# The weights of the first choices applied on ScalarE in a mixture-of-experts combination

**Profile.** One profiled execution on the slowest core, in us unless ns is written; L12 is line 12 of the kernel. 1 busy time (PEld: TensorE's weight loads), 2 busy tenths in 40 slices (PEclk: granted clock), 3 DMA queues, 4 the chain that ended last, 5 costly groups with the idle time before them and its releaser, 6 DMA issues.

```text
span 1768.5 us, 49365 instructions
## 1 busy us (share of the span) xinstructions
PE 1635.5 (92%) x19353; PEld 1169.0 (66%) x19353; DVE 990.8 (56%) x2079; ACT 978.9 (55%) x1851; POOL 830.3 (47%) x906
## 2 busy tenths in 40 slices
PE   7899999999998999999999799888889999999996
PEld 5444444444446999998778566555557999986664
DVE  6687798777773222222999677444443222227775
ACT  5666566666664444444555565555545444446664
POOL 7233587777773554544022101655653555542332
PEclk9999999999999999999999899999999999999999
DMA  9900003000004777775343100111112232314332
GB/s 350 376 2 2 10 29 94 29 24 29 29 26 122 232 222 225 224 225 152 97 142 90 51 3 9 38 40 36 38 37 72 85 97 82 97 56 112 98 98 68
DMA packets 172420, 170.02 MB, mean 96 GB/s; under 512 B 20800, under 2 KB 139584, under 8 KB 169248
## 3 DMA queue, kind: packets, MB, share of 16 engines
q1 hardware_dynamic: 151440, 128.76, 24.1%
q0 software_dynamic: 16832, 34.64, 5.7%
q10 hardware_dynamic: 3920, 3.46, 0.7%
HBM read 97.16 MB, written 69.63 MB: 94 GB/s over the span
## 4 chain that ended last, share of the span: by engine, by line
PE 83%; issue 5%; DVE 5%; ACT 3%; DMA 2%; SPq 1%; POOL 0%; another core or an unknown queue 0%; ACTq 0%; DVEq 0%; POOLq 0%
PE ps L1787 13%; PE ps L1778 12%; PE ps L1581 12%; PE ps L1605 5%; PE ps L1543 4%; PE ps L1737 4%; PE ps L1672 4%; PE ps L1741 4%; PE ps L1709 4%; PE ps L1826 3%; PE ps L1814 3%; PE ps L1544 3%; PE ps L1718 2%; ACT s_PX L850 2%; PE ps L1676 2%
## 5 line engine op out<-in xcount | busy, mean ns | idle before, releaser
L594 POOL DMA_INDIRECT xd<-s_XN,s_slots x256 | 251.0, 980 | 132.8 <-issue 56.7
L784 ACT ACTIVATE s_S<-ps 128x1024 f32<-128x1024 f32 x192 | 196.7, 1025 | 179.2 <-PE ps L1581 176.6
L1444 DVE TENSOR_TENSOR s_PP<-ps,s_S 128x1024 f32<-128x1024 f32 x192 | 234.8, 1223 | 100.0 <-PE ps L1581 71.6
L1581 PE MATMUL ps<-s_QM,s_KK 32*128 32x512 f32 x1536 | 222.6, 645 | 37.8 <-issue 31.7
L850 ACT ACTIVATE s_PX<-ps,s_scl 128x1024 f32<-128x1024 f32 x128 | 135.7, 1111 | 204.6 <-PE ps L1718 204.6
L1294 DVE TENSOR_REDUCE s_RS<-ps 128x8 f32<-128x1024 f32 x128 | 150.6, 1218 | 145.7 <-PE ps L1676 129.4
L627 POOL TENSOR_SCALAR_AFFINE_SELECT s_S<-s_S 128x1024 f32<-128x1024 f32 x128 | 140.0, 1094 | 144.5 <-ACT s_S L784 144.0
L611 POOL DMA_INDIRECT yd<-s_Y,s_to x142 | 136.3, 960 | 144.2 <-DVE s_to L1381 110.3
L865 ACT ACTIVATE s_HH<-ps,s_LG 128x256 f32<-128x256 f32 x284 | 124.8, 474 | 141.7 <-PE ps L1778 137.9
L611 POOL DMA_INDIRECT yd<-s_XN,s_to x128 | 122.9, 960 | 129.4 <-DVE s_to L1381 102.3
L865 ACT ACTIVATE s_XN<-ps,s_b1s 128x256 f32<-128x256 f32 x256 | 113.2, 474 | 126.2 <-PE ps L1778 124.1
(11 more groups left out here) (222 smaller groups left out, 3033.6 us busy)
## 6 DMA issues: line engine op xcount, KB each, us to landing
s_W<-in_up_w SPq DMA_DIRECT2D x71, 256.0 KB
s_W<-in_down_w SPq DMA_DIRECT2D x71, 256.0 KB
s_X<-xd SPq DMA_DIRECT2D x135, 132.0 KB
xd<-s_zero SPq DMA_DIRECT2D x16, 1056.0 KB, 18.1
s_YG<-yd SPq DMA_DIRECT2D x32, 256.0 KB, 3.5
s_XN<-yd SPq DMA_DIRECT2D x32, 256.0 KB, 3.9
yd<-s_zero SPq DMA_DIRECT2D x7, 1056.0 KB, 27.5
s_DBt<-in_down_b SPq DMA_DIRECT2D x71, 64.0 KB
```

Source lines behind the costliest of these rows:

```text
L594: e.indirect_dma_start(out=xd, out_offset=bass.IndirectOffsetOnAxis(ap=m.slots[:, k, i:i + 1], axis=0), in_=m.XNp[:, i, 0:C + 1], in_offse ...
L784: e.mul(m.S1[u % 3][:], m.PA, 1.0 / 64.0).then_inc(s.ev1, 1)
L1444: e.tensor_tensor(m.PP[u % 4][:], m.PB[u % 2], m.S1[u % 3][:], ALU.mult).then_inc(s.prod, 1)
L1581: return e.matmul(out, m.KK[k][32 * r:32 * r + 32, kind, kc * P:(kc + 1) * P], m.QM[k][32 * r:32 * r + 32, kind, :, qc * P:(qc + 1) * P], ...
```

**Old kernel.**

| what | value |
|---|---|
| time, median of 3 (lowest, highest) | 1767.55 us (1764.47, 1769.43) |
| profiled execution: its time, its span | 1769.75 us, 1768.5 us |
| mean granted TensorE clock | 0.987 of full |
| busy over the whole span: PE, DVE, ACT, POOL | 92%, 56%, 55%, 47% |
| L1339, the first choices' products, from 1595 us on | 64 instructions of 128x128 on VectorE, 13.8 us busy (0.86 us for four) |
| L1342, the second choices' products and the sums | 64 instructions of 128x128 on VectorE, 24.0 us busy |
| L998, the tanh of a pair | 16 instructions of 128x512 on ScalarE, 9.6 us busy |

**Reference program.**

```python
gates_k, idx_k = jax.lax.top_k(scores, K)            # K = 2 choices per token
gates_k = gates_k / jnp.sum(gates_k, axis=-1, keepdims=True)
...
gathered = out[idx_k, loc_c]
y = jnp.einsum('tk,tkd->td', gates_k * valid, gathered)
...
g = _silu(y)
x = x + s * g                                        # s: output of the second attention
```

**Change tried.** The four products of the first choices' results with their weights move from VectorE's `combine_last` to a new function on ScalarE, which is called in each turn between the separation of the keys and the copy of the values. VectorE waits for ScalarE's signal `ffirst`, then does the second choices' products and the sums. The waits for the load and for the free buffer move along. Two semaphores of another place (`scl_a`, `scl`) are merged into one.

```diff
+def first_choices(e, m, s, p):
+
+    z = p % NF
+    e.wait_ge(s.zg[z], 32 * (p // NF + 1))
+    if p >= NF:
+        e.wait_ge(s.fx, p - NF + 1)
+    for c in range(4):
+        i = e.mul(m.ZU[z][:, c, :], m.ZG[z][:, c, 0, :], m.wgt[:, 0, 4 * p + c:4 * p + c + 1])
+    i.then_inc(s.ffirst, 1)
...
@@ scalar_program
             keys_copy(e, m, s, t + 2)
             keys_apart(e, m, s, t + 2)
+        for p in pairs_combined(t):
+            first_choices(e, m, s, p)
         if t + 1 < NB:
             value_pad(e, m, s, t + 1)
...
@@ def combine_last(e, m, s, o, p):
     z = p % NF
     U, ZG = m.ZU[z], m.ZG[z]
-    e.wait_ge(s.zg[z], 32 * (p // NF + 1))
-    if p >= NF:
-        e.wait_ge(s.fx, p - NF + 1)
+    e.wait_ge(s.ffirst, p + 1)
     for c in range(4):
-        o.mark(e.tensor_scalar(U[:, c, :], ZG[:, c, 0, :], m.wgt[:, 0, 4 * p + c:4 * p + c + 1], None, ALU.mult))
-    for c in range(4):
-        o.wait(o.n - 3 + c)
         i = e.scalar_tensor_tensor(U[:, c, :], ZG[:, c, 1, :], m.wgt[:, 1, 4 * p + c:4 * p + c + 1], U[:, c, :],
                                    ALU.mult, ALU.add)
     i.then_inc(s.fcomb, 1)
```

More of the change, by code:

```diff
@@ L414, in semaphores @@
         "zw", "zv", "xw", "qp", "kp", "vp", "qs", "ks", "vn", "q4", "k4"))
-    s.scl_a, s.scl, s.max, s.maxv, s.neg, s.mturn, s.mvt = (sem(n) for n in (
-        "scl_a", "scl", "max", "maxv", "neg", "mturn", "mvt"))
+    s.scl, s.max, s.maxv, s.neg, s.mturn, s.mvt = (sem(n) for n in (
+        "scl", "max", "maxv", "neg", "mturn", "mvt"))
     s.sc, s.ex, s.wv, s.rec, s.yn, s.o1, s.given = (sem(n) for n in ("sc", "ex", "wv", "rec", "yn", "o1", "given"))
@@ L420, in semaphores @@
     s.out = [sem(f"l_out{k}") for k in range(NF)]
-    s.fcomb, s.ftanh, s.taken, s.fex, s.fx = (sem(n) for n in ("fcomb", "ftanh", "taken", "fex", "fx"))
+    s.ffirst, s.fcomb, s.ftanh, s.taken, s.fex, s.fx = (sem(n) for n in ("ffirst", "fcomb", "ftanh", "taken", "fex", "fx"))
     return s
@@ L953, in scalar_program @@
         if g == NG - 2:
-            e.activation(m.scl[:, 1:2], m.scl[:, 0:1], ACT.Exp, scale=-1.0).then_inc(s.scl_a, 1)
+            e.activation(m.scl[:, 1:2], m.scl[:, 0:1], ACT.Exp, scale=-1.0).then_inc(s.scl, 1)
         if g == NG - 1:
@@ L976, in scalar_program @@
     keys_apart(e, m, s, 1)
-    e.wait_ge(s.scl, 1)
+    e.wait_ge(s.scl, 2)
     maximum_copy(e, m, s, 0)
@@ L1467, in vector_program @@
     end_dve(e, m, s, o, NG - 2, 2)
-    e.wait_ge(s.scl_a, 1)
+    e.wait_ge(s.scl, 1)
     o.mark(e.tensor_scalar(m.scl[:, 1:2], m.scl[:, 1:2], 1.0, None, ALU.add))
```

**Effect.** Slower: a run takes 2.9% more time than it did.

The changed kernel takes 1817.81 us (median of 8 runs, 1814.86 to 1823.81); the kernel before, on the same chip, 1768.08 us. The ratio is 1.0288 with a 95% interval of 1.0269 to 1.0306: slower by about 50 us. The prediction was 1804 us (1793 to 1814): the right side, and too little. The profiled execution spans 1816.7 us, 48.2 more than before.

A forecast was written before the change was run, and what follows sets the result against it. One chain through all engines sets each last-stage turn. Six turns at +3.8 (22.8), three at +3.5 (10.5), +1.8 and +2.2 in the last two full turns, -0.8 at closing: +36.5, so 1804 us, range 1793 to 1814.

The forecast's parts named there:

- VectorE is held up by ScalarE's place in its own order: Last stage: VectorE's program stands still until ScalarE's products, queued behind the key separation, end 6.10 us after the first exponentials start.
- The terms of the delay: TensorE's restart per turn: 7.75 us instead of 3.91 with one pair, 9.2 instead of 5.69 with two; sum +36.5 us.
- What follows L1328 hangs on it by the same distances: After VectorE keeps the output, later work shifts by the same +3.8 or +3.5 us; no later wait gives it back.
- the upper side: Remark on TensorE in the last stage: longer gaps could lower its clock; no microseconds given.
- VectorE's relief of 0.8 us a pair: Four products, 0.86 us a pair, leave VectorE; in the closing turn, with ScalarE free early, this gives -0.8 us.
- the other side of the forecast: Rival: ScalarE's products ready before VectorE needs them; relief 1.6 us per two-pair turn, 0.8 at end; near 1760; faster 0.04.

**Why the prediction was right in its direction and too small.**

The main cause of the measured 50 us: the moved products stand late in ScalarE's program, behind the separation of the keys, and VectorE's program stands still until they are done, 5.14 us in nearly every turn that still prepares keys. TensorE then waits 3.5 us in such a turn with one pair of sequences and 4.67 us in one with two. In nine of the eleven turns its clock then falls to half, and it does the next matmuls slowly. The waits make up 33 us of the loss and the slow matmuls 16. With the same products moved ahead of the first exponentials, and nothing else changed, the kernel took 1764.27 us, 0.9969 of the kernel before.

- *VectorE is held up by ScalarE's place in its own order; every engine's program is a queue.* Right. Computing the products on ScalarE at the same place without VectorE waiting for them cost nothing that could be measured (1772.58 us, ratio 1.0009), so it is the waiting and not ScalarE's load. With VectorE's two steps exchanged, so that it kept the output before it waited for the products, TensorE's first release came early, but TensorE then waited 2.52 us for the maxima that stand next in VectorE's program, and the kernel took 1801.29 us. The Trainium skill, "PSUM — Partial Sum Buffer", section "Engine vs sequencer instructions", says that the queues of ScalarE, VectorE and GpSimd are strictly first in, first out. The traces here agree: nothing behind VectorE's 5.14 us of waiting was done during it.
- *The terms of the delay: +3.8 in each of six turns, +3.5 in three, +1.8 and +2.2 in the two without keys, -0.8 at the end, 36.5 in all.* The right kind, somewhat too large. Measured were 3.57 in a turn with one pair at full clock, 2.96 with two (TensorE went on 8.65 us after the first exponentials, before 5.69), 1.23 and 2.03 in the two without keys, and 0.8 less at the end: 32.8 us by the same sum, and 32.3 in the stage of the kernel whose TensorE was kept busy in its wait. Most of the difference is a product of 128 columns, taken as 0.36 us; four took 1.26 us and eight 2.43, so one added 0.29 to 0.32. The products also began 4.57 us after the first exponentials, not 4.66. That these terms came out 3.7 us too large hid a part of what the next step left out.
- *"What follows L1328 hangs on it by the same distances"* (L1328 is the step in which VectorE keeps the output, and which releases TensorE). This is the step that failed. The distance from TensorE's restart to the second exponentials was 3.64 us before, and stayed so only where the clock held (1688.77 to 1692.42 us, 3.65). After other waits of the same kind the granted clock was 0.50, which is 1.2 GHz, and the same work took 5.84 us (1668.84 to 1674.68); in the nine slow turns it took 5.20 to 6.31 us. The prediction named the falling clock in a remark about the upper side and gave it no microseconds; it was worth 16 us, a third of the loss. It is shown by filling the waits with matmuls that nobody reads: the clock was 1.00 in all of the eleven turns, and the stage fell from 216.76 to 200.18 us, the whole time from 1817.81 to 1799.79 us, although TensorE did more. With this term the sum would have been 36.5 + 16 = 52.5, or with the measured terms 32.8 + 16.0 = 48.8 against 48.9 in the traces.
- *VectorE's relief of 0.8 us a pair (the products that it no longer computes).* It is there, but in the change as made it showed only in the closing turn. With the products ahead of the first exponentials it showed in the turns with two pairs as well: 14.20 us against 15.94. That is what the other side of the forecast had described; its condition, products ready before VectorE comes to them, was not met by the change. Where it was met, the kernel came out at 0.9969 of the time before, some 5 us faster, near the 7 us that this rival was given.

The Trainium skill, "TensorE: Matmul & The Clock Gate", section "What's actually happening", says that the clock has two levels, half and full; the section "HAM oscillation — how this bites in real kernels" there tells of a loop in which TensorE waits in each round, drops to half, and starts every round slowly. The traces agree as to the levels (0.50 and 1.00 in the two stretches behind the wait) and as to the mechanism, a clock that falls to half around TensorE's wait. They differ in that not every round paid: of the turns with a 3.50 us wait some have a mean clock of 1.00 and 17.74 us, others 0.91 and 19.29.

**What to carry to other kernels.**

Before work is moved to an engine with time to spare, read where in that engine's order it will stand, and at what time the first engine's order comes to its result: with one queue for each engine, everything behind the wait pays, and releasing one step early only shows the next one. Put the moved work into idle time that lies ahead of the point where it is needed; here ScalarE had 2.91 us of it ahead of the first exponentials in most turns, and using it turned +50 us into -5. And where a change makes TensorE wait for microseconds in a loop in which it did not wait before, price the half clock after the wait as a term of the sum, by the same stretch at full and at half clock. Such a term is a range, for the clock need not fall in every round: here it cost nothing in two turns and 1.6 to 2.7 us in each of nine.

**What the runs showed of the hardware that was not expected.**

- The same wait of 3.50 us was followed by half clock in one turn and by full clock in another (1.08 and 0.65 us for the same 32 matmuls). In the profile of the changed kernel, turns 25 and 28 kept 1.00; the other turns with one pair had 0.83 to 0.91. What decides it was not tested.
- The low clock need not begin at the restart. In turn 22 of the changed kernel the first 32 matmuls behind the wait took 0.65 us, and 32 others that began 2.53 us later took 2.09 us in place of 1.17.
- A shorter wait was enough as well. With the changed kernel's VectorE keeping the output before it combines the pairs, TensorE waited 2.52 us between the weighing and the scores, and in five of the six such turns with one pair the 32 matmuls after the wait took 1.58 to 2.09 us in place of 1.17.
- With seventeen matmuls of 512 bf16 columns put into TensorE's wait (3.83 us, and 1.00 us of idle time left behind them), the granted clock of the turn was 1.00.
